# Two transformer layers on one core: the gates' chain moved from setup into the first attention, and one-column activations ahead of new functions

**Profiler page.** The page is one execution under the profiler, slowest core; times in us unless marked ns, Lnnn a source line. Parts: engine busy times, 40 slices in busy tenths (PEclk is TensorE's granted clock), DMA queues, the critical chain, the costliest instruction groups (busy, mean ns, idle before and its releaser), DMA issues. The chain is left out here.

```text
span 1306.7 us, 40041 instructions
## 1 busy us (share of the span) xinstructions
PE 1133.7 (87%) x16626; PEld 592.4 (45%) x16627; DVE 824.1 (63%) x2700; ACT 830.8 (64%) x1185; POOL 253.1 (19%) x267
## 2 busy tenths in 40 slices
PE   5878999999999996298358999999999999779993
PEld 4433334454445544276123434454444553546662
DVE  5885768776768743511557777777767861564554
ACT  4446797899797784143326878899787887323331
POOL 2560100000000000277260000100100000135672
PEclk9688999999999997599678999999999999689997
DMA  4422003202200000221361311500300000011123
GB/s 147 151 51 79 24 19 82 60 22 59 64 3 6 4 3 2 47 53 53 102 158 33 92 47 49 130 4 4 88 3 4 5 5 3 11 32 40 47 48 113
DMA packets 42316, 63.67 MB, mean 49 GB/s; under 512 B 9808, under 2 KB 32624, under 8 KB 41008
## 3 DMA queue, kind: packets, MB, share of 16 engines
q1 hardware_dynamic: 29200, 31.80, 8.4%
q0 software_dynamic: 11936, 27.63, 8.2%
q10 hardware_dynamic: 1008, 1.77, 0.8%
HBM read 45.20 MB, written 14.91 MB: 46 GB/s over the span
## 5 line engine op out<-in xcount | busy, mean ns | idle before, releaser
L1191 ACT ACTIVATE probs_at<-st 128x1024 f32<-128x1024 f32 (+3 forms) x640 | 554.4, 902 | 100.1 <-PE st L1126 48.5
L1126 PE MATMUL st<-qs,ks 128*32 128x512 bf16 (+3 forms) x5120 | 369.7, 351 | 13.0 <-DMA qs<-shrow_at 7.4
L1093 PE MATMUL mx<-ks,qs 128*32 128x512 bf16 (+3 forms) x4096 | 336.2, 352 | 29.5 <-DMA ks<-k_parts 6.2
L1144 PE MATMUL av<-probs_at,vs 128*32 128x512 f32 (+3 forms) x2560 | 296.3, 530 | 1.3 <-issue 0.9
L1217 DVE CUSTOM_DVE_ANT_0 junk_at<-mx,maskN 128x384 f32<-128x384 f32 (+3 forms) x512 | 242.0, 486 | 57.1 <-PE mx L1093 53.2
L1213 DVE CUSTOM_DVE_ANT_0 relu_at<-mx,relu_at 128x512 f32<-128x512 f32 x256 | 176.8, 690 | 106.2 <-PE mx L1093 103.4
L1093 PEld LDWEIGHTS mx<-ks,qs 128*32 128x32 bf16 x4096 | 113.4, 96 | 230.5 <-DVE mxp_at L1217 59.8
L1126 PEld LDWEIGHTS st<-qs,ks 128*32 128x32 bf16 x5120 | 138.1, 97 | 128.1 <-ACT probs_at L1191 43.6
L1215 DVE TENSOR_REDUCE mxp_at<-mx 128x1 f32<-128x512 f32 x256 | 176.3, 689 | 25.6 <-PE mx L1093 24.1
L1180 ACT ACTIVATE relu_at<-mx 128x512 f32<-128x512 f32 x256 | 154.7, 604 | 54.3 <-PE mx L1093 48.6
L1502 POOL DMA_INDIRECT taken<-table,token x71 | 68.3, 962 | 236.8 <-DVE token L1477 207.9
(11 more groups left out here) (288 smaller groups left out, 1152.3 us busy)
## 6 DMA issues: line engine op xcount, KB each, us to landing
ks<-k_parts POOLq DMA_DIRECT2D x18, 384.0 KB, 5.7
qs<-q_parts POOLq DMA_DIRECT2D x18, 384.0 KB, 9.4
weights<-in_w_dram SPq DMA_DIRECT2D x16, 256.0 KB, 4.0
back<-eo SPq DMA_DIRECT2D x8, 512.0 KB, 5.6
kd_at<-kd_parts POOLq DMA_DIRECT2D x8, 288.0 KB, 6.7
table<-rows SPq DMA_DIRECT2D x8, 260.0 KB, 4.7
weights<-in_dw_dram SPq DMA_DIRECT2D x3, 576.0 KB, 6.2
weights<-in_gw_dram SPq DMA_DIRECT2D x3, 528.0 KB, 6.6
```

The costliest lines, as they stand in the source:

```text
L1093: mm = pe.matmul(buf[z:z + 32, 0:w], QS[p][:, j, (4 * Q + qb) * P + z:(4 * Q + qb) * P + z + 32], keys, start=True, stop=True, tile_positi ...
L1126: mm = pe.matmul(st[half][z:z + 32, y, off:CH], KS[p][:, j, kb * P + z:kb * P + z + 32], QS[p][:, j, Q * CH + off:(Q + 1) * CH], start=Tru ...
L1144: mm = pe.matmul(avb[32 * j:32 * j + 32, off:CH], VS[p][:, kb, j, :], probs[:, s % 2, j, off:CH], start=kb == 0, stop=kb == TPC * Q + 3, t ...
L1191: act.activation(probs[:, s % 2, 2 * half:2 * half + 2, off:CH], st[half][:, :, off:CH], ACT.Exp, scale=SCALE).then_inc(exp_done[half], 1)
```

**Old kernel.**

- median of 3 runs: 1306.35 us (1301.5 to 1307.87)
- profiled execution: 1308.51 us, span 1306.7 us, granted clock 0.933
- TensorE matmul busy: 1133.7 us (87%)
- ScalarE busy: 830.8 us (64%)
- VectorE busy: 824.1 us (63%)
- GpSimd busy: 253.1 us (19%)
- table loads of ScalarE: 11 of 1.28 us

**Computes.**

```python
x = L0_attn_x                                            # 1 x 2048 x 128
mod = (silu(L0_c) @ L0_wmod).reshape(1, 6, 1, -1)
sa, ca, ga, sb, cb, gb = (mod[:, i] for i in range(6))
ga = (2 * (ga >= 0) - 1) * maximum(abs(ga), 0.25)        # the gates; gb the same
h = layernorm(x) * (1 + ca) + sa
x = x + ga * attention0(h)                               # 16 heads of 8, causal; latent K and V, rope
h = layernorm(x) * (1 + cb) + sb
x = x + gb * experts0(h)                                 # 8 experts, top 2, gelu
# second layer alike: its own mod and gates, attention1, then experts with silu and a shared expert
```

**Patch.** The seven VectorE operations of the gates leave the end of `open_first` and go into VectorE's program of the first attention, ahead of the first maximum of the second group of heads; `sign` gets a tile of its own, and TensorE waits for the finished output weights before the output products. Beside that, ScalarE runs an activation of one column ahead of the places where a function is first used.

```diff
 # open_first, VectorE, after the last residue
-                v.wait_ge(rows_out, 1)
-                g2, s2 = m.gates[:].rearrange("p a d -> p (a d)"), sign
-                v.tensor_scalar(s2, g2, 0., 2., ALU.is_ge, ALU.mult).then_inc(gates.sem, 1)
...
-                for l in range(2):
-                    v.tensor_tensor(m.wo[l], m.wo[l], m.gates[:, 2 * l], ALU.mult).then_inc(weights_ready, 1)
 # attention
+        sign = None if L else sb("sign", [P, CH])
 # attention, TensorE
                     elif kind == "out":
+                        pe.wait_ge(s_("wo_ready"), 2)
                         pe.wait_ge(mx_free, freed(ATTT_AT[x]))
 # attention, ScalarE
+                m.first_use(act, ACT.Exp)
                 act.wait_ge(s_("stored2"), 16 * (1 + 2 * L))
 # attention, VectorE
+                second_group = min(k for k, (kind, x) in enumerate(ROT) if kind == "max" and x[0] == 1)
+
+                def set_gates():
+                    g2, s2, chain = m.gates[:].rearrange("p a d -> p (a d)"), sign[:], Count(s_("gates_chain"))
+                    v.tensor_scalar(s2, g2, 0., 2., ALU.is_ge, ALU.mult).then_inc(chain.sem, 1)
+                    v.wait_ge(chain.sem, chain.next())
+                    v.tensor_scalar(s2, s2, -1., None, ALU.add).then_inc(chain.sem, 1)
+                    v.wait_ge(chain.sem, chain.next())
+                    v.tensor_tensor(g2, g2, s2, ALU.mult).then_inc(chain.sem, 1)
+                    v.wait_ge(chain.sem, chain.next())
+                    v.tensor_scalar(g2, g2, .25, None, ALU.max).then_inc(chain.sem, 1)
+                    v.wait_ge(chain.sem, chain.next())
+                    v.tensor_tensor(g2, g2, s2, ALU.mult).then_inc(chain.sem, 1)
+                    v.wait_ge(chain.sem, chain.next())
+                    for l in range(2):
+                        v.tensor_tensor(m.wo[l], m.wo[l], m.gates[:, 2 * l], ALU.mult).then_inc(s_("wo_ready"), 1)
...
                     buf = mxb[k % MXBUF]
+                    if L == 0 and k == second_group:
+                        set_gates()
                     v.wait_ge(mx_ready, RB + k + 1)
 # route, ScalarE
                 ln.take_root(act)
+                m.first_use(act, ACT.Exp)
...
                     act.activation(f2(val[:]), f2(val[:]), ACT.Exp).then_inc(exp_out, 1)
+                m.first_use(act, ACT.Silu if L else ACT.Gelu)
 # experts0, ScalarE, at its end
+        m.first_use(act, ACT.Sqrt)
 # Memory
+        self.warm, self.warmed = sb("warm", [P, 8]), 0
+    def first_use(self, act, function):
+        act.activation(self.warm[:, self.warmed:self.warmed + 1], self.identb[:, 0:1], function)
+        self.warmed += 1
```

More of the change, by code:

```diff
@@ L330, in open_first @@
         xn, hT = free_q[:, 0:T].rearrange("p (b d) -> p b d", d=D), free_q[:, T:2 * T]
-        mod, sign = free_k[:, 0:W_MOD], free_k[:, W_MOD:W_MOD + 4 * D]
+        mod = free_k[:, 0:W_MOD]
         cen, sq = (free_k[:, W_MOD + 8 * D + i * CH:W_MOD + 8 * D + (i + 1) * CH].rearrange("p (b l) -> p b l", l=LAT) for i in range(2))
@@ L346, in open_first @@
         silu_done, bc_done, cols_ready, rows_ready, rows_out = (m.sem(n) for n in ("silu_done", "bc_done", "cols_ready", "rows_ready", "rows_out"))
-        gates, modc_ready, weights_ready = Count(m.sem("gates_chain")), Count(m.sem("modc_ready")), m.sem("weights_ready")
+        modc_ready, weights_ready = Count(m.sem("modc_ready")), m.sem("weights_ready")
         names = "turned ht_ready lat_ready lat_var lat_root latn_ready latT_turned latT_ready v_ready v_out proj_ready proj_used cos_done hi_done r_done mid_done lo_done".split()
```

**After the run.** Run time stayed within half a per cent, up by 0.43%.

| | before | after |
|---|---|---|
| median | 1305.9 us (1301.5 to 1312.02, 10 runs) | 1309.97 us (1306.91 to 1314.91, 10 runs) |
| ratio after / before | | 1.0043, 95% interval 1.0028 to 1.0059 |
| profiled execution | 1308.51 us, span 1306.7 us | 1314.91 us, span 1313.1 us |
| granted clock, whole span | 0.933 | 0.923 |

The change made the kernel 0.43% slower, about 4 to 6 us. Single executions spread over some 10 us, so the profiled spans (6.4 us apart) are not the measure of the change; the traces are read stage by stage.

What follows compares the result with a forecast made beforehand. No single engine was taken to bound the kernel: VectorE's row maxima and TensorE's in-order stream wait for each other in turn. Terms -0.2 + 3.4 - 1.6 = +1.6 us on 1306.35 gave 1308 us, range 1302 to 1312.

Steps and rivals of the forecast that it cites:

- Taking the chain out of setup gains 0.2 us: End of setup: the first maximum comes at most 0.28 us earlier, counted as 0.2, as SyncE's last store also ends the block.
- The chain lies on the path at its new place: Before the second group's first maximum: VectorE has no idle time, TensorE already waits 0.54 us, so nothing hides 3.4 us.
- The cost of the chain is its own length: Before the second group's first maximum: the operations beside idle GpSimd take 3.2 us, with the gaps 3.4 us.
- Two table loads of 1.28 us leave the path: Before the first exponential, and once in the second layer: at most 2.6 us gained, 1.6 counted, as other waits follow soon.
- The loads in front of Gelu, Silu and the last Sqrt fall into idle time: At those three functions: the table loads already fall into idle time, so moving them gains nothing.
- a late shift row that costs 4 us more: Delayed shift row lands behind other transfers: 5.1 us and about 4 us more return, 1315 us; slower by over 0.5%: 0.10.

**Why the prediction held its range, and where its sum was off.**

The main cause of the measured loss: the chain of 3.24 us was put where VectorE had no wait. In front of the second group's first maximum it runs back to back with the operations on either side, and TensorE, which next needs VectorE to free a buffer, waits 3.54 us instead of 0.54. With the chain put back in setup and the activations kept, the kernel took 1305.02 us against 1305.07 us before (ratio 1.0003, 0.9987 to 1.0019); with the same chain put some 35 us earlier, where VectorE is idle while TensorE waits for the third unit's shift row (its turned maxima, sent by a DMA), 1306.28 us (1.0006, 0.9993 to 1.0019); with the chain left where the change put it and the activations taken out, 1309.76 us (1.0045, 1.0027 to 1.0064).

The forecast was 1308 us, within 0.5% of before, with 1302 to 1312 as the range. Measured were 1309.97 us and 1.0043, 1.0028 to 1.0059. The range held, and the measured ratio is within half a per cent, though its interval reaches beyond. But it is a measurable loss of some 4.5 us, and the sum said 1.6: the gain that was counted on did not come, and the chain cost more than its own length. Both errors point the same way and add up to 2.9 us; the range was wide enough for them. Point by point:

- *Taking the chain out of setup gains 0.2 us, since SyncE's last store ends the block almost as late.* Right: TensorE's first product for a maximum began at 60.16 instead of 60.35 us.
- *The chain lies on the path at its new place, 3.4 us without busy GpSimd work beside it.* Right in mechanism: it took 3.24 us, and the operations that had taken 1.38 and 1.26 us in setup took 0.42 and 0.43 us. The Trainium skill, "SBUF — State Buffer", section "SBUF: two separate sides", says that VectorE and GpSimd share one pair of ports under an exclusive lock, held for a whole instruction. The trace agrees as far as it goes: the two slow operations began beside GpSimd work of 54.49 to 56.99 us, and the same form at 58.04 us, behind that work, took 0.43 us.
- *The cost of the chain is its own length.* This term was mis-sized, 3.4 us against 4.68: the distance between VectorE's last reductions of the fourth and fifth unit grew from 41.45 to 46.13 us. TensorE sat idle through the wait and was then granted half its clock for about 3.4 us (0.51 at 164.4 to 167.8 us, where before it was 1.00). With TensorE given 3.2 us of needless multiplications inside the wait, the clock stayed at 1.00 and the distance grew by 3.01 us only. So 1.67 us of the 4.68 were the clock, which the sum had left out. The Trainium skill, "TensorE: Matmul & The Clock Gate", section "What's actually happening", says that a monitor sets the clock by how busy the array has recently been; the two traces agree.
- *Two table loads of 1.28 us leave the path, of which 1.6 us remain.* This step failed: no gain was measured. With the activations as the only change the ratio was 1.0003 (0.9987 to 1.0019), an interval into which the 1.6 us only just fit; and taking the activations out of the changed kernel left its time where it was, 1309.76 against 1309.97 us (1.0045 and 1.0043 of before). The first load did leave the path, and the first exponential came early (74.87 instead of 77.20 us). But TensorE then waited for a transfer that came later than before: the differences of the keys, which GpSimd prepares and sends. TensorE's timeline, after:

```profile
86.90 0.62 PE L1079 MATMUL mx<-kd_at,qs 128*32 128x512 bf16 x4 [3.49 <-DMA kd_at<-kd_parts]
```

before:

```profile
85.94 0.40 PE L1093 MATMUL mx<-kd_at,qs 128*32 128x512 bf16 x4 [0.61 <-DMA kd_at<-kd_parts]
```

and with the activations as the only change:

```profile
87.92 0.62 PE L1093 MATMUL mx<-kd_at,qs 128*32 128x512 bf16 x4 [4.81 <-DMA kd_at<-kd_parts]
```

  The wait grew from 0.61 to 3.49 and 4.81 us; with the chain at its new place and no activations it was 0.71 us. In all five traces with the activations the products that wait for this transfer began at 86.9 to 88.1 us, in the two without at 85.9 and 86.3 us; why the transfer came later was not taken apart. Behind the long wait the clock fell too (0.51 mean over 86 to 100 us after, 1.00 before). In the trace of the changed kernel the delay that this made ended in a wait that was there anyway, for the third unit's shift row (5.2 us before, 2.6 us after). With the activations as the only change 2.26 us of it were left at the fourth unit's last reduction (161.25 against 158.99 us), though in an execution of 1313.71 us, far above that kernel's median. In the second layer the first exponential began 7.43 us behind the issue of its shift row after and 8.49 us before, a gain of 1.1 us; by the seventh exponential that was lost (16.11 against 15.35 us). Why was not taken apart there either.
- *The loads in front of Gelu, Silu and the last Sqrt fall into idle time.* No gain was seen from them, as said, though no run moved them alone.
- *As the way to a clearly slower time, a late shift row that costs 4 us more.* It did not come: from 160 to 206 us TensorE waited for no transfer.

With the terms as the runs measured them, and the activations put at nothing, -0.19 + 4.68 + 0 = 4.5 us, which lies between the difference of the medians (4.1 us) and 0.43% of 1306 us (5.6 us).

**What to carry to other kernels.**

Work moved "into a wait" must be moved into one that the trace shows at that very instruction: the same chain cost 4.7 us at a place that the program's order suggests and nothing measurable at one where VectorE's row has idle time before it. Price a new wait of TensorE with what its clock may lose behind it, not with its length alone: here 1.67 us on top of 3.0. And before a load or a set-up is taken out of a path, look at what the path needs next: here a transfer on GpSimd's queue, for which TensorE already waited 0.6 us, did not come earlier.

**What the runs showed of the hardware.**

- TensorE's wait of 3.54 us for the chain was followed, from 0.7 us behind its end, by some 3.4 us at half its clock; one of 2.75 us, which the narrow repeats left, by the same from 1.0 us behind its end. With the wait filled by wide multiplications (0.30 us left idle) the clock stayed full. The half stretch cost 1.67 us.
- A half stretch also came without such a wait: in the kernel without the activations the clock was 0.50 from 92 to 98 us, behind waits of at most 1.05 us. In the kernel before, with nearly the same waits, it was 1.00 there. So the length of the last wait alone does not tell whether the clock falls.
- Repeats of a tile of 128 keys passed at 0.056 us each (0.8 us for 14), of 512 keys at 0.22 us (3.24 us for 15): filling this wait took the wide tile.
- The conversion of the first unit's 128x16 maxima to bf16 on VectorE took 1.27 us in the trace of before and 0.41 us in that of after, at the same point of the program. In both a GpSimd operation ran beside it, and it ended 0.03 to 0.05 us behind the end of that operation (69.07 and 69.04 us; 68.03 and 67.98 us). So the spread of about 1 us at the start of the attention goes with where in a GpSimd operation the conversion happened to begin; no run moved that alone.
